# Four attention and feed-forward layers: the beginning written out tile by tile, six unread matmuls, and a query split moved to GpSimd

## The edit

- The first eight steps of the first attention are written out as `first_tile` on TensorE, ScalarE and VectorE, and in straight order on GpSimd. Tile 0's parts are transposed by 24 matmuls on TensorE and copied into place by ScalarE and VectorE, no longer by DMA. Tile 1 is projected and split before the scores of tile 0.
- Six matmuls whose result nobody reads stand on TensorE: two ahead of the first tile's transposes, four behind the second's.
- The low part of the first weights' second piece is made by VectorE, no longer by GpSimd, and the first query projection waits for three pieces only. The context of tiles 0 to 3 is split ahead of the attention.
- In the second attention the low halves of the queries and the second copy of the high halves are made on GpSimd; ScalarE leaves the fp32 queries in `qn` for it.
- In both attentions half of tile 2's query projection stands at the end of the step row of tile -1, half of tile 3's at that of tile 0.

```diff
+LATE_Q_AT = {0: (2,), 1: (3,)}
...
-                if k == 2:
-                    sp.wait_ge(first_low, 1)
...
+                if BB == 0:
+                    return
+                sp.wait_ge(nb_qparts, BB + 1)
                 sp.dma_start_transpose(qst(b).rearrange("p (r t) -> p r t", t=S), q_parts[:, :]).then_inc(nb_qturned, 16)
...
-            def q_lo(b):
-
-                pool.wait_ge(nb_qhi, b + 1)
+            def q_lo(n, b):
+
+                pool.wait_ge(nb_qhi, n * B + b + 1)
+                if n:
+                    pool.tensor_copy(q_part_slots[:, 2], q_part_slots[:, 0])
                 pool.tensor_tensor(q_part_slots[:, 1], qn[:, :].rearrange("p (m c d) -> p m c d", m=2, d=ND),
                                    q_part_slots[:, 0], ALU.subtract).then_inc(nb_qparts, 1)
...
                 if rope:
-                    roped_q(0)
-                    roped_k(0)
-                    q_lo(0)
-                    k_lo(0)
-                for j in range(-G, UNITS):
+                    for b in range(2):
+                        roped_q(b)
+                        roped_k(b)
+                        q_lo(n, b)
+                        k_lo(b)
+                    ctx_low(4)
+                    ctx_low(5)
+                    max_lo(0, 0)
+                    ctx_low(6)
+                    ctx_low(7)
+                else:
+                    q_lo(n, 0)
+                for j in range(0 if rope else -G, UNITS):
                     b, g = divmod(j, G)
                     f, p = b + 1, b + 2
-                    if rope and b == -1 and g in CTX_AT:
...
-                    if rope and g == 4 and p < B:
-                        q_lo(p)
+                    if g == (4 if rope else 3) and p < B:
+                        q_lo(n, p)
...
-            pool.wait_ge(raw_loaded[0], 16)
-            src, scale = landed(0, 1)
-            hi, lo = split_to(0, 1)
-            scaled = rope_flat[:, 0:QKV // PIECES]
-            pool.tensor_scalar(scaled, src, scale, 1.0, ALU.mult, ALU.mult).then_inc(first_scaled, 1)
-            pool.wait_ge(first_scaled, 1)
-            pool.wait_ge(hi_split, 2)
-            pool.tensor_tensor(lo, scaled, hi, ALU.subtract).then_inc(first_low, 1)
-            ctx_low(0)
             pool.wait_ge(const_loaded, 16)
             pool.tensor_copy(ident_16[:, :], ident)
+            for t in range(4):
+                ctx_low(t)
...
+                        if b in (2, 3):
+                            pe.wait_ge(nb_max_rows_act, n * B + b - 1)
...
-                        pe.wait_ge(nb_kturned, 16 * (BB + 1))
+                        if BB:
+                            pe.wait_ge(nb_qturned, 16 * BB)
+                            pe.wait_ge(nb_kturned, 16 * BB)
+                        else:
+                            pe.wait_ge(nb_home, 3)
+                            pe.wait_ge(nb_vlo, 2)
...
+                def unread(m):
+
+                    for _ in range(m):
+                        pe.matmul(bank[S0][:, :], wqh[:, 0, 0:P], wqh[:, 0, :], start=True, stop=True)
+
+                def turn_parts():
+
+                    pe.wait_ge(n_consts, 1)
+                    pe.wait_ge(nb_qparts, 1)
+                    for r in range(16):
+                        mm = pe.transpose(halves16((PT0, PT1)[r // 8])[:, r % 8 * P:(r % 8 + 1) * P],
+                                          q_parts[:, r * P:(r + 1) * P], ident_16[:, :])
+                        if r % 8 == 7:
+                            mm.then_inc(nb_qfirst, 1)
+                    pe.wait_ge(nb_kparts, 1)
+                    for r in range(8):
+                        mm = pe.transpose(halves16(S0)[:, r * P:(r + 1) * P], k_parts[:, r * P:(r + 1) * P], ident_16[:, :])
+                    mm.then_inc(nb_kfirst, 1)
+
+                def first_tile():
+
+                    pe.wait_ge(first_low, PIECES - 1)
+                    proj_q(0, (0, 1, 2, 3))
+                    weights("w_qkv0", 0)
+                    proj_kv(0)
+                    proj_q(1, (0, 1, 2, 3))
+                    turn_tile(0, 2)
+                    turn_tile(0, 3)
+                    proj_kv(1)
+                    turn_parts()
+                    scores(0, 0)
+                    scores(0, 1)
+                    scores(0, 2)
+                    turn_tile(0, 4)
+                    scores(0, 3)
+                    scores(0, 4)
+                    turn_tile(0, 5)
+                    scores(0, 5)
+                    scores(0, 6)
+                    turn_tile(0, 6)
+                    scores(0, 7)
+                    turn_max(0)
+                    turn_tile(0, 7)
+                    proj_q(2, (0, 1))
+
                 if n == 0:
+                    pe.wait_ge(hi_split, 1)
+                    unread(2)
                     turn_tile(0, 0)
                     turn_tile(0, 1)
-                    weights("w_qkv" + name, 0)
-                    pe.wait_ge(first_low, 1)
-                    proj_q(0, (0, 1, 2, 3))
-                    proj_kv(0)
+                    unread(4)
+                    first_tile()
                 else:
                     normed(4, early)
-                for j in range(-G, UNITS + 4):
+                for j in range(0 if n == 0 else -G, UNITS + 4):
...
-                    if g in PROJ_Q_AT and p < B:
-                        proj_q(p, PROJ_Q_AT[g])
-                    if n == 0 and b == -1 and g in (1, 3, 4):
-                        for t in {1: (2, 3), 3: (4, 5), 4: (6, 7)}[g]:
-                            turn_tile(0, t)
+                    q_at = LATE_Q_AT if p in (2, 3) else PROJ_Q_AT
+                    if g in q_at and p < B:
+                        proj_q(p, q_at[g])
...
+                    if g == 7 and b <= 0:
+                        proj_q(p + 1, (0, 1))
...
-                    for slot in (0, 2):
-                        op = act.activation(q_part_slots[:, slot], src.rearrange("p (m c d) -> p m c d", m=2, d=ND), ACT.Copy,
-                                            scale=scale)
+                    parts = src.rearrange("p (m c d) -> p m c d", m=2, d=ND)
+                    op = act.activation(q_part_slots[:, 0], parts, ACT.Copy, scale=scale)
+                    if rope:
+                        op = act.activation(q_part_slots[:, 2], parts, ACT.Copy, scale=scale)
+                    else:
+                        op = act.activation(qn[:, :], src, ACT.Copy, scale=scale)
                     op.then_inc(nb_qhi, 1)
...
-                q_part(0)
-                v_part(0)
-                k_part(0)
-                if n == 0:
+                def first_tile():
+
                     inverse_roots(0, 1)
                     flow_norm(0, 1)
-                for j in range(-G, UNITS + 4):
+                    v_part(0)
+                    q_part(0)
+                    k_part(0)
+                    inverse_roots(0, 2)
+                    act.wait_ge(nb_qfirst, 1)
+                    act.activation(q_home[0][:, 0:1024], halves16(PT0), ACT.Copy).then_inc(nb_home, 1)
+                    act.wait_ge(nb_kfirst, 1)
+                    act.activation(k_home[0], halves16(S0), ACT.Copy).then_inc(nb_home, 1)
+                    v_part(1)
+                    tile_high(0, 2)
+                    tile_high(0, 3)
+                    flow_norm(0, 2)
+                    q_part(1)
+                    k_part(1)
+                    inverse_roots(0, 3)
+                    flow_norm(0, 3)
+                    for t in range(4, B):
+                        tile_high(0, t)
+                        ctx_high(t)
+                    spread_max(0)
+                    high(NUMBER["w_out0", 0], 0)
+                    high(NUMBER["w_out0", 0], 1)
+
+                if n == 0:
+                    first_tile()
+                else:
+                    q_part(0)
+                    v_part(0)
+                    k_part(0)
+                for j in range(0 if n == 0 else -G, UNITS + 4):
...
-            ctx_high(0)
+            for t in range(4):
+                ctx_high(t)
...
+                elif k == 0:
+                    op.then_inc(first_low, 1)
...
-                    if rope:
-                        cs, sn = cosw[:, b, :].unsqueeze(1), sinw[:, b, :].unsqueeze(1)
-                        dve.wait_ge(nb_projq, BB + 1)
-                        if b:
-                            dve.wait_ge(nb_qn, b)
-                        products(heads(bank[Q][:, :], 32), heads(rope_a, 32), heads(rope_b, 32), cs, sn, 32, nb_rope_q)
-                    else:
-                        dve.wait_ge(nb_qhi, BB + 1)
-                        for m in range(2):
-                            op = dve.scalar_tensor_tensor(q_part_slots[:, 1, m], heads(bank[Q][:, m * 256:(m + 1) * 256], 16),
-                                                          0.25 * UNSCALE, q_part_slots[:, 0, m], ALU.mult, ALU.subtract)
-                        op.then_inc(nb_qlo, 1)
```

(137 more changed lines are left out.)

## The computation

```python
x = x + _L0_xattn_ref(_layernorm(x), ctx_4096, ctx_4096, itok, Wq, Wk, Wv, Wo)   # 32 heads of 16, 8 key heads, with rotary angles
...
x = x + _L2_xattn_ref(_layernorm(x), ctx_4096, ctx_4096, Wq, Wk, Wv, Wo)         # the same sizes, no rotation
...
def _L0_xattn_ref(query, key, value, position_ids, Wq, Wk, Wv, Wo):
    ...
    q = q * cos + _rotate_half(q) * sin
    k = k * cos + _rotate_half(k) * sin
    ...
    scores = jnp.einsum('bhqd,bhkd->bhqk', q, k) * scale
    probs = jax.nn.softmax(scores, axis=-1)
    ctx = jnp.einsum('bhqk,bhkd->bhqd', probs, v)
    ...
    return jnp.einsum('bsf,fe->bse', ctx, Wo)
```

## Baseline

| | before |
|---|---|
| median of 3 runs | 2109.25 us |
| lowest and highest | 2105.99 and 2111.8 us |
| the profiled execution's own time | 2109.68 us |
| its span in the profile | 2107.9 us |
| TensorE busy | 1967.9 us (93%) |
| VectorE busy | 1591.5 us (76%) |
| ScalarE busy | 1348.0 us (64%) |
| GpSimd busy | 207.1 us (10%) |
| mean granted clock of TensorE | 0.979 |

### One profiled run, no edit

The page is one execution under the profiler, slowest core; times in us unless marked ns, Lnnn a source line. Parts: engine busy times, 40 slices in busy tenths (PEclk is TensorE's granted clock), DMA queues, the critical chain, the costliest instruction groups (busy, mean ns, idle before and its releaser), DMA issues.

```text
span 2107.9 us, 39938 instructions
## 1 busy us (share of the span) xinstructions
PE 1967.9 (93%) x13904; PEld 1136.3 (54%) x13904; DVE 1591.5 (76%) x4123; ACT 1348.0 (64%) x3913; POOL 207.1 (10%) x217
## 2 busy tenths in 40 slices
PE   4898999999999999999976799999899999999779
PEld 2554444466666666666644465444555555555444
DVE  7787555787777777777777687767898898988873
ACT  5774111387777777777753684444788888888621
POOL 4781000000000000000000463000000000000020
PEclk8999999999999999999998998999999999999999
DMA  5420102144444444443440330211134333333201
GB/s 188 111 57 31 60 30 71 51 92 95 93 83 100 106 83 93 87 110 73 91 94 11 81 81 2 100 51 51 50 67 94 87 77 89 66 90 85 63 6 41
DMA packets 320232, 157.65 MB, mean 75 GB/s; under 512 B 309792, under 2 KB 309792, under 8 KB 312992
## 3 DMA queue, kind: packets, MB, share of 16 engines
q1 hardware_dynamic: 320032, 155.09, 31.1%
HBM read 77.44 MB, written 2.10 MB: 38 GB/s over the span
## 4 chain that ended last, share of the span: by engine, by line
PE 57%; DVE 25%; ACT 9%; issue 5%; POOL 3%; DMA 1%; ACTq 0%; SPq 0%; POOLq 0%; DVEq 0%
PE bank L766 53%; ACT hid L1736 4%; DVE hid L2357 3%; DVE masked L2316 3%; DVE negmax L2320 2%; DVE x L2329 2%; DVE oT_lo L2347 2%; DVE wa_lo L1850 2%; POOL pT L702 1%; ACT bd_hi L1613 1%; ACT probs L1695 1%; ACT k L1632 1%; DVE negmax_n L2025 1%; DVE stats L1873 1%; DVE wo_lo L1850 1%
## 5 line engine op out<-in xcount | busy, mean ns | idle before, releaser
L766 PE MATMUL bank<-xnT_hi,wa_hi 128*128 128x512 f16 x736 | 278.8, 379 | 4.7 <-PE bank L766 1.8
L766 PE MATMUL bank<-xnT_hi,wa_lo 128*128 128x512 f16 x736 | 278.8, 379 | 0.0
L766 PE MATMUL bank<-xnT_lo,wa_hi 128*128 128x512 f16 x736 | 278.8, 379 | 0.0
L766 PE MATMUL bank<-wo_hi,oT_hi 128*128 128x512 f16 x576 | 221.7, 385 | 27.7 <-DVE oT_lo L2347 26.4
L2357 DVE SCALAR_TENSOR_TENSOR hid<-probs,inv_total,hid 128x256 f16<-128x256 f32 (+1 forms) x512 | 179.9, 413 | 81.7 <-ACT hid L1736 81.7
L766 PE MATMUL bank<-wo_lo,oT_hi 128*128 128x512 f16 x576 | 221.7, 385 | 0.0
L766 PE MATMUL bank<-wo_hi,oT_lo 128*128 128x512 f16 x576 | 221.2, 384 | 0.0
L766 PE MATMUL bank<-wa_hi,xnT_hi 128*128 128x512 f16 (+3 forms) x640 | 203.9, 324 | 8.9 <-DVE wa_lo L1850 3.6
L766 PE MATMUL bank<-wa_lo,xnT_hi 128*128 128x512 f16 (+3 forms) x640 | 203.7, 324 | 0.0
L766 PE MATMUL bank<-wa_hi,xnT_lo 128*128 128x512 f16 (+3 forms) x640 | 203.5, 324 | 0.0
L1695 ACT ACTIVATE probs<-bank,negmax,rms_r 128x256 f32<-128x256 f32 x256 | 141.0, 561 | 93.8 <-DVE negmax L2313 93.8
(11 more groups left out here) (259 smaller groups left out, 4802.0 us busy)
## 6 DMA issues: line engine op xcount, KB each, us to landing
raw<-in_w_qkv_dram SPq DMA_DIRECT2D x18, 1536.0 KB, 6.9
raw<-in_w_out_dram SPq DMA_DIRECT2D x18, 1024.0 KB, 5.2
raw<-in_w_ffn_dram SPq DMA_DIRECT2D x15, 1024.0 KB, 4.9
pT<-hid SPq DMA_TRANSPOSE x256, 3.0
raw<-in_w_ffn0d_dram SPq DMA_DIRECT2D x7, 512.0 KB, 3.5
x<-in_x_dram SPq DMA_DIRECT2D x4, 512.0 KB, 10.7
expert_b<-in_ctxT_dram SPq DMA_DIRECT2D x4, 512.0 KB, 13.1
expert_b<-in_expert_b_dram SPq DMA_DIRECT2D x1, 2048.0 KB, 8.5
```

The lines of the kernel that those rows point to most:

```text
L766: mm = pe.matmul(dst, l, r, start=start and k == 0, stop=stop and k == n - 1)
```

## Timing with the edit

About level: a run takes 0.25% more time than it did.

| | before | after |
|---|---|---|
| median (15 runs each) | 2107.93 us | 2113.76 us |
| lowest and highest | 2105.95 to 2112.46 us | 2112.86 to 2115.8 us |
| ratio, 95% interval | | 1.0025 [1.0018, 1.0032] |
| span in the profile | 2107.9 us | 2112.5 us |

The account below looks back on a forecast made before the run. A chain of small steps between engines was taken to bound the first 70 us, nearly full TensorE the rest. Gains of about 4, 2 and 1.5 us, other terms even, were summed to 8 us less: 2101 us, range 2092 to 2110.

Parts of the forecast that it names:

- nearly nothing comes of it: Second attention: VectorE loses 16 pieces of 0.41 us, but with TensorE busy 19.50 of 20 us almost no time is won.
- The sum: Whole kernel: all forecast gains and costs together, 8 us less than before, giving 2101 us.
- For the first tile about 1.5 us more, which the early half projection gives back: Second attention's start: GpSimd takes about 1.5 us more than VectorE took; the early half projection returns about the same.
- 4 us of stall: First 70 us: the 4.07 us wait for the second tile's transposed keys goes away, winning about 4 us.
- 2 us of clock: Beginning: TensorE's 13.5 us of busy time at clock 0.83 would give back about 2 us at full clock.
- The exchange of the DMA transposes for 24 on TensorE: Beginning: 24 short transposes and three evictions, roughly 2.5 us, against one removed DMA round trip, taken as even.
- 1.5 us in the beginning: Beginning: half a query projection ahead of the loop fills idle time, winning about 1.5 us.
- 1.5 us in the second attention: Second attention's start: the early half projection gives back about the 1.5 us that GpSimd's first tile costs.
- full clock in the beginning: Beginning: TensorE's busy time there would run at full clock instead of 0.83, winning about 2 us.
- The strongest way to the other side: First turned scores 8 us later, GpSimd's second-attention start adds 1.5 us, 4 us won: 2115 us; slower had chance 0.14.

## Review

### Why the prediction was wrong

The main cause of the slowdown is the move of the second attention's query split (the low halves and the second copy of the high halves) to GpSimd, where it is one subtraction of 1.16 us and one copy of 0.61 us per tile. With it back on VectorE and ScalarE and all else as changed, the kernel took 2101.9 us instead of 2113.76 us; with it alone put into the kernel before, the time rose from 2107.31 to 2119.67 us.

- **In the second attention "nearly nothing comes of it".** This is the step that failed. TensorE was busy 19.50 of 20 us there, and I read this as a bound that relief of VectorE could not lower. That was right, and it says nothing on what happens when work goes to another engine. GpSimd made the probabilities' low halves, which TensorE waits for to form the sums. It was busy only 13.11 of 20 us before, but the new 1.77 us stand in its queue ahead of the next unit's low half: TensorE waited for it 1.4 us in every tile where it had not waited for it at all, its busy time fell to 16.78 of 20 us and the tile period rose from 14.32 to 15.67 us, 1.35 us. The same unit's low half came 5.0 us later than with the split on VectorE at 1203 us of the span and 10.8 us later at 1260 us, four tiles on: 5.8 us. The sum had this term at nothing for every tile but the first. Over the whole second attention (from the last addition to `x` ahead of it to the last unit's low half) the profiled executions took 143.2 us before, 151.3 us after, and 142.8 us with the split back on VectorE.
- **For the first tile about 1.5 us more, which the early half projection gives back.** Between ScalarE's last piece of the first queries and the issue of their transpose lie 1.85 us instead of 0.85 us, so the piece itself costs 1.0 us. But at 1203 us the units were 5.0 us behind the kernel with the split on VectorE, of which only 1.9 us were there when the stage began: the start costs 3.1 us. TensorE is idle for 4.61 us instead of 2.91 us ahead of the first scores, in part because its projection had run earlier, and the granted clock from 1170 to 1180 us is 0.58, where it was 0.83 before and 0.98 with the split on VectorE. The other kernels with the split off VectorE have 0.50, 0.54 and 0.66 there. The six matmuls of the half projection took 2.72 us at this clock, and 1.46 us in the kernel with the split on VectorE. That the clock makes up the 2 us beyond the piece is the likely reading; no run separates the two. Start and four steady tiles make 8.9 us of the 11 to 12 us; the rest is not placed.
- **The beginning: 4 us of stall, 2 us of clock.** The 4.07 us wait for the second tile's transposed keys is gone, as forecast, but not its time: with the beginning alone changed, TensorE's waits from 20 to 70 us sum to 18.2 us instead of 17.1 us, since waits for VectorE's row maxima and rotary products came in its place. The exchange of the DMA transposes for 24 on TensorE was taken as even, and the start of the first turned scores is in keeping with this: 48.52 us instead of 48.13 us. They start at 52.59 us in the changed kernel, where the half projection of tile 2, 2.72 us at the low clock, stands ahead of them. The clock did not rise: over the four stretches of 10 us from 30 to 70 us it was 0.50, 0.86, 0.83 and 0.83 before and 0.75, 0.50, 0.73 and 1.00 after. With the beginning alone changed the kernel gained 2.7 us, not 6 us.
- **The half projections: 1.5 us in the beginning, and 1.5 us in the second attention.** Not shown. With them the kernel took 2101.9 us and without them 2104.59 us, both with the split on VectorE, but the intervals of the two ratios overlap (0.9961 to 0.9988 and 0.9978 to 0.9997). In the profiled executions the second attention is 142.8 us long with them and 143.0 us without, and the first attention's last unit comes no earlier with them.
- **The six unread matmuls.** The forecast had full clock in the beginning. Without them the time was 2100.7 us instead of 2101.9 us, no difference beyond the noise. With them the first projection's matmuls reached 0.38 us earlier, but it started 1.17 us later.
- **The strongest way to the other side** named 2115 us, near the 2113.76 us measured, by luck: it had the first unit late by 8 us (its turned scores start 4.5 us later) and GpSimd's piece at the start alone, and missed that this piece comes back in every tile. At the end of the first attention the changed kernel was only 0.2 us behind the one before; the loss stands in the second. The sum without the split, 8 us less, was nearer: 5.4 us were measured, with the beginning's part too large in it.

Two further runs show that this is a ring of engines waiting for each other and not GpSimd's load. With the copy on ScalarE, GpSimd has 0.61 us less per tile, yet the period stays at 15.61 us and the time at 2113.7 us, since ScalarE now delays the exponentials. With GpSimd's piece three units later the period is 15.6 us in two tiles and 16.1 and 16.9 us in the next two, and the time is 2121.2 us, since TensorE waits up to 2.3 us for the next tile's transposed queries and keys instead. With the piece on VectorE no such wait appears: its two halves took 0.77 us there, straight from the projection's bank. The Trainium skill says under "Optimizing GPSIMD Operations" of the page "Perfetto Trace Analysis": "Prefer implementations on other engines where possible." By that sentence the trace agrees, with 1.16 us for the subtraction on GpSimd and 0.77 us on VectorE; but what decided here was the place in the ring.

### What to carry to other kernels

A busy share of 66% on an engine did not show that a piece could be put there: look at who waits for that engine's next result, and how long they can wait for it, because an in-order queue in a ring passes the piece on to the bounding engine once the slack is used. Relief of an engine that is not the bound had nothing to earn here, so such a move is to be judged by the receiving engine. A wait that goes away is not a gain until the waits behind it are looked at: here others took its place. A change of several parts can hide a gain of 5 us behind a loss of 11 us; time each part on its own.

### What the runs showed of the hardware

The granted clock went with the length of TensorE's idle time ahead of the second attention's first scores. In the four kernels with the split off VectorE that idle time was 4.1 to 4.6 us, and the mean granted clock from 1160 to 1184 us was 0.72 in each; in the four with it on VectorE the idle time was 2.8 to 2.9 us and the clock 0.86 in each. The low stretches of these means stand at 0.50. That is the lower of the clock's two levels (1.2 of 2.4 GHz); 128x256 matmuls started 0.21 us apart in it and not 0.11 us. Matmuls run only for the clock brought the 128x512 matmul from 0.63 to 0.38 us sooner, but took their own time at the low clock. And an instruction of VectorE of 0.17 us took 1.20 us in every tile of the changed kernel, where it fell into a low half of GpSimd's.
